# Causal attention: queries and keys from bf16 triples in 128-row tiles to rounded-fp32 pairs in 64-row tiles, with masks, maxima and value products rearranged

## The diff under test

q and k become two parts in the rounded-fp32 type (FP32R), and three products of parts (hi·hi, hi·lo, lo·hi) are stacked: 48 rows, and one more for the maximum. Even heads stand at partitions 0 to 63, odd heads at 64 to 127. The block attention keeps its code under another name. In the projection the bf16 splits on ScalarE and GpSimd go away: TensorE transposes the fp32 rows, ScalarE writes the rounded part, VectorE the difference.

```diff
-                for k in range(12):
-                    a, f = divmod(k, 4)
-                    last = pe.transpose(pP[k // 6][:, k % 6, :], parts[:, n % 4, a, f * P:(f + 1) * P], IDB[:, :])
+                    for f in range(4):
+                        last = pe.transpose(pP[n % 2][:, f, :], qk[:, n % 2, f * P:(f + 1) * P], IDF[:, :])
...
-                act.activation(PB[:, k % 2, 6:12, i * P:(i + 1) * P], pP[1], ACT.Copy).then_inc(pba_ready, 1)
+                    act.activation(PB[:, k % 2, 0:4, i * P:(i + 1) * P], pP[n % 2], ACT.Copy).then_inc(pba_ready, 1)
...
-                dve.tensor_copy(PB[:, k % 2, 0:6, i * P:(i + 1) * P], pP[0]).then_inc(pbd_ready, 1)
+                    dve.wait_ge(pba_ready, n + 1)
+                    dve.tensor_tensor(PB[:, k % 2, 4:8, i * P:(i + 1) * P], pP[n % 2],
+                                      PB[:, k % 2, 0:4, i * P:(i + 1) * P].bitcast(FP32), ALU.subtract).then_inc(pbd_ready, 1)
```

In the causal attention (new function attend_causal):

```diff
+        stk = sb("stk", [P, NPAR, 2, HG // 2, T], FP32R)
+        pM = [PS[:, 2 * i:2 * i + 2, :] for i in range(2)]
+        pS = [PS[:, i, :] for i in (4, 5, 6)]
...
-                        dve.reduce_max(mx[:, par, TC * (2 * p + x) + i, k:k + 1], s[:, 0:w], AX.X).then_inc(m_got, 1)
+                dve.wait_ge(m_put, n + 1)
+                dve.reduce_max(mx[:, (NC * g + c) % 2, 2 * p:2 * p + 2, i, k], pM[n % 2][:, :, 0:w], AX.X).then_inc(m_got, 1)
...
+                for x in range(2):
+                    r = rows_of(x, R_MAX)
+                    last = pe.matmul(out[:, x, 0:w], stk[r, g % NPAR, 0, p, qt * P:(qt + 1) * P],
+                                     stk[r, g % NPAR, 1, p, k * QC:k * QC + w], start=True, stop=k != c)
+                if k == c:
+                    for x in range(2):
+                        r = rows_of(x, P // 2)
+                        pe.matmul(out[:, x, w - P:w], HV[r, 0, :], MQ[r, 0, :], start=False, stop=False)
+                    for x in range(2):
+                        r = rows_of(x, P // 2)
+                        last = pe.matmul(out[:, x, w - P // 2:w], HV[r, 1, :], MQ[r, 1, P // 2:P], start=False, stop=True)
...
-                    rows = slice(0, ROWS[e % 2])
-                    last = pe.matmul(o[:, off:QC], stk[rows, g % NPAR, 1, e, kt * P:(kt + 1) * P],
+                    rows = rows_of(e % 2, R_MAX + 1)
+                    last = pe.matmul(pS[n % 3][:, off:QC], stk[rows, g % NPAR, 1, e // 2, kt * P:(kt + 1) * P],
...
+                for heads in ((0, 1), (2,), (3,)):
+                    if 0 <= s < NS * GG:
+                        score(s, heads)
+                    if heads != (3,):
+                        item()
+                while len(items) > 1:
+                    item()
+                if 0 <= s - PVLAG < NS * GG:
+                    weigh(s - PVLAG)
+                item()
```

More of the change, by code:

```diff
@@ L34 @@
 LEAD_B = 21
+PARTS_Q = [0, 0, 1]
+PARTS_K = [0, 1, 0]
+R_BASE = [0, 64]
+R_MAX = 3 * D
 TERMS = [[0, 0, 1, 1, 0, 2], [0, 1, 0, 1, 2, 0]]
@@ L78, in project_phase @@
         qk = sb("qk", [P, 2, 2 * C], FP32)
-        r1 = sb("r1", [P, 2, 2 * C], FP32)
-        parts = sb("parts", [P, 4, 3, 2 * C], BF16)
-        PB = sb("PB", [P, 2, 12, QC], BF16)
         IDF = sb("IDF", [P, P], FP32)
         IDB = sb("IDB", [P, P], BF16)
+        if causal:
+            PB = sb("PB", [P, 2, 8, QC], FP32R)
+        else:
+            r1 = sb("r1", [P, 2, 2 * C], FP32)
+            parts = sb("parts", [P, 4, 3, 2 * C], BF16)
+            PB = sb("PB", [P, 2, 12, QC], BF16)
         st = sb("st", [P, N, 6], FP32)
@@ L104, in project_phase @@
         pV = [PS[:, i, 0:C] for i in (4, 5)]
-        pP = [PS[:, i, :].bitcast(BF16)[:, 0:6 * P].rearrange("p (n t) -> p n t", n=6) for i in (6, 7)]
+        if causal:
+            pP = [PS[:, i, :].rearrange("p (n t) -> p n t", n=4) for i in (6, 7)]
+        else:
+            pP = [PS[:, i, :].bitcast(BF16)[:, 0:6 * P].rearrange("p (n t) -> p n t", n=6) for i in (6, 7)]
         consts = sem("consts")
@@ L134, in project_phase @@
         LQ = 6 if causal else 2
-        LP = LQ + 3
+        LP = LQ + (2 if causal else 3)
         NSTAT = 2 if causal else 1
@@ L161, in _ @@
                 sp.wait_ge(pba_ready, TC * (k + 1))
-                sp.dma_start(pt[b].rearrange("n p t -> p n t")[:, :, c * QC:(c + 1) * QC], PB[:, k % 2, :, :])\
+                sp.dma_start(pt[b].rearrange("n p t -> p n t")[:, :, c * QC:(c + 1) * QC],
+                             PB[:, k % 2, :, :].bitcast(FP32) if causal else PB[:, k % 2, :, :])\
                   .then_inc(pt_stored[k % 2], 16)
@@ L188, in total @@
                 if n >= 2:
-                    pool.wait_ge(hi_ready, n - 1)
-                    pool.wait_ge(r1_ready, n - 1)
+                    pool.wait_ge(pt_done, n - 1)
                 pool.tensor_tensor(qk[:, n % 2, :], ra[:, n % 2, :], rb[:, n % 2, :], ALU.add).then_inc(qk_ready, 1)
             if causal:
-                total(0)
-            for n in range(N + 1):
+                for n in range(N):
+                    total(n)
+            for n in range(0 if causal else N + 1):
                 if n < N:
@@ L202, in _ @@
                         .then_inc(r1_ready, 1)
-                if causal and n + 1 < N:
-                    total(n + 1)
                 if n:
@@ L236, in evacuate, with values @@
                 last.then_inc(ht_ready, 1)
+            def values(n):
+                act.wait_ge(qkv_done, n + 1)
+                act.activation(V[:, n, :, 0:D], pV[n % 2].rearrange("p (h d) -> p h d", h=H), ACT.Copy).then_inc(v_ready, 1)
             def high(n):
-                if causal:
-                    act.wait_ge(qkv_done, n + 1)
-                    act.activation(V[:, n, :, 0:D], pV[n % 2].rearrange("p (h d) -> p h d", h=H), ACT.Copy).then_inc(v_ready, 1)
                 act.wait_ge(qk_ready, n + 1)
@@ L255, in parts_out @@
                     act.wait_ge(pt_stored[k % 2], 16 * (k // 2))
-                act.activation(PB[:, k % 2, 6:12, i * P:(i + 1) * P], pP[1], ACT.Copy).then_inc(pba_ready, 1)
+                if causal:
+                    act.activation(PB[:, k % 2, 0:4, i * P:(i + 1) * P], pP[n % 2], ACT.Copy).then_inc(pba_ready, 1)
+                else:
+                    act.activation(PB[:, k % 2, 6:12, i * P:(i + 1) * P], pP[1], ACT.Copy).then_inc(pba_ready, 1)
             def root(k, i):
@@ L271, in _ @@
                     evacuate(s)
-                if 0 <= s - LQ < N:
+                if causal and 0 <= s - LQ < N:
+                    values(s - LQ)
+                if not causal and 0 <= s - LQ < N:
                     high(s - LQ)
-                if 0 <= s - LQ - 1 < N:
+                if not causal and 0 <= s - LQ - 1 < N:
                     middle(s - LQ - 1)
@@ L378, in parts_out @@
                     dve.wait_ge(pt_stored[k % 2], 16 * (k // 2))
[L379 removed]
+                if causal:
+                    dve.wait_ge(pba_ready, n + 1)
+                    dve.tensor_tensor(PB[:, k % 2, 4:8, i * P:(i + 1) * P], pP[n % 2],
+                                      PB[:, k % 2, 0:4, i * P:(i + 1) * P].bitcast(FP32), ALU.subtract).then_inc(pbd_ready, 1)
+                else:
+                    dve.tensor_copy(PB[:, k % 2, 0:6, i * P:(i + 1) * P], pP[0]).then_inc(pbd_ready, 1)
             dve.wait_ge(consts, N_CONST)
@@ L436, in transpose_parts @@
             def transpose_parts(n):
[L437 to L440, removed]
-                for k in range(12):
-                    a, f = divmod(k, 4)
-                    last = pe.transpose(pP[k // 6][:, k % 6, :], parts[:, n % 4, a, f * P:(f + 1) * P], IDB[:, :])
+                if causal:
+                    pe.wait_ge(qk_ready, n + 1)
+                    if n >= 2:
+                        pe.wait_ge(pbd_ready, n - 1)
+                    for f in range(4):
+                        last = pe.transpose(pP[n % 2][:, f, :], qk[:, n % 2, f * P:(f + 1) * P], IDF[:, :])
+                else:
+                    pe.wait_ge(lo_ready, n + 1)
+                    if n:
+                        pe.wait_ge(pbd_ready, n)
+                        pe.wait_ge(pba_ready, n)
+                    for k in range(12):
+                        a, f = divmod(k, 4)
+                        last = pe.transpose(pP[k // 6][:, k % 6, :], parts[:, n % 4, a, f * P:(f + 1) * P], IDB[:, :])
                 last.then_inc(pt_done, 1)
@@ L454, in _, with attend_blocks @@
                     transpose_parts(s - LP)
-def attend_phase(nc, PS, V, causal, pt, mask_q, mask_k, identf, identb, m_dram, y_out, early=(), cleared=None):
+def attend_blocks(nc, PS, V, pt, mask_q, mask_k, identf, identb, m_dram, y_out):
     ctx = ExitStack()
     with ctx:
-        ph = Phase(nc, ctx, "TB" if causal else "TA")
+        ph = Phase(nc, ctx, "TA")
         sb, sem = ph.sb, ph.sem
         GG = B * NG
[L469 to L474, removed]
+        E = 1
+        STEPS = [(c, TC * c + i, i * P) for c in range(NC) for i in range(TC)]
```

(67 more changed lines are left out.)

319 lines of the change are left out of this document (296 added, 23 removed).

## The program it belongs to

```
x = x + attn32(layernorm(x))                 # bidirectional attention in blocks of 32 rows, 16 heads of 16
# causal layer: B=2, T=2048, C=256, 16 heads, D=16
h = conv3(layernorm(x)); q, k, v = split(h @ attn_w); q, k = rope(q), rope(k)
scores = einsum('bqhd,bkhd->bhqk', q, k) / sqrt(D)
scores = where(causal, scores, -1e30)
y = einsum('bhqk,bkhd->bqhd', softmax(scores), v); x = x + y @ proj_w
x = x + moe(x)                               # router picks one of 4 experts per row
```

## The kernel as it stood

| what | value |
|---|---|
| median of 3 runs | 2241.18 us (2238.77 to 2243.62) |
| span of the profiled execution | 2239.4 us |
| PE, DVE, ACT, POOL busy in the span | 1813.8, 1231.4, 993.0, 372.4 us |
| row maxima of the causal attention, L687 | 1280 instructions, 693.3 us busy |
| exponentials of the causal attention, L660 | 1280 instructions, 608.4 us busy |
| first maxima, by windows of 20 us | from about 720 us |
| last exponentials, by windows of 20 us | to about 1675 us |
| ACT and DVE busy in 1640 to 1660 us | 16.68 and 0.68 us |
| projection, 560 to 650 us: DVE, POOL, ACT, PE busy | 75.50, 54.10, 43.45, 63.47 us |

### Profiler output for the unedited kernel

The page is one execution under the profiler, slowest core; times in us unless marked ns, Lnnn a source line. Parts: engine busy times, 40 slices in busy tenths (PEclk is TensorE's granted clock), DMA queues, the critical chain, the costliest instruction groups (busy, mean ns, idle before and its releaser), DMA issues. The chain is left out here.

```text
span 2239.4 us, 33438 instructions
## 1 busy us (share of the span) xinstructions
PE 1813.8 (81%) x12012; PEld 858.1 (38%) x12012; DVE 1231.4 (55%) x2659; ACT 993.0 (44%) x1989; POOL 372.4 (17%) x381
## 2 busy tenths in 40 slices
PE   6945777716773699999999999999988539999998
PEld 4632333403442132323232323232327526666665
DVE  5724434248871987888787878787806302112221
ACT  3531333413452166666676767676673301111111
POOL 3661000034566000000000000000000230000000
PEclk9977999958896599999999999999998569999999
DMA  3359788360435521607050404040007451111110
GB/s 126 114 129 132 95 107 117 38 185 11 150 132 131 74 81 19 158 14 154 7 94 4 65 4 64 4 65 4 8 6 236 135 105 36 34 36 36 35 36 18
DMA packets 183269, 167.72 MB, mean 75 GB/s; under 512 B 97825, under 2 KB 156961, under 8 KB 182082
## 3 DMA queue, kind: packets, MB, share of 16 engines
q1 hardware_dynamic: 172866, 149.73, 32.2%
q0 software_dynamic: 8080, 13.14, 2.5%
q10 hardware_dynamic: 2160, 2.70, 0.4%
HBM read 101.52 MB, written 64.39 MB: 74 GB/s over the span
## 5 line engine op out<-in xcount | busy, mean ns | idle before, releaser
L687 DVE TENSOR_REDUCE mxTB<-PS 128x1 f32<-128x512 f32 (+3 forms) x1280 | 693.3, 603 | 187.0 <-PE PS L765 93.9
L660 ACT ACTIVATE PRTB<-PS 128x512 f32<-128x512 f32 (+3 forms) x1280 | 608.4, 537 | 277.0 <-PE PS L810 156.3
L810 PE MATMUL PS<-stkTB 128*128 128x512 bf16 (+7 forms) x1280 | 379.9, 353 | 4.3 <-ACT PRTB L660 3.6
L839 PE MATMUL PS<-PRTB,V 128*17 128x512 f32 (+3 forms) x2560 | 296.0, 534 | 31.6 <-ACT OTTB L668 31.6
L759 PE MATMUL PS<-stkTB 64*128 64x512 bf16 (+3 forms) x1280 | 237.0, 367 | 39.9 <-DVE mxTB L687 20.3
L1231 PE MATMUL PS<-WV,xTD 128*128 x560 | 249.0, 598 | 0.9 <-DVE xTD L1183 0.9
L759 PEld LDWEIGHTS PS<-stkTB 64*128 64x128 bf16 x1280 | 61.8, 93 | 337.0 <-DVE mxTB L687 230.2
L1201 DVE TENSOR_TENSOR uD<-sgD,PS 128x1024 f32<-128x1024 f32 x35 | 42.7, 1221 | 258.7 <-PE PS L1231 258.7
L810 PEld LDWEIGHTS PS<-stkTB 97*128 97x128 bf16 (+1 forms) x1280 | 112.5, 97 | 181.8 <-ACT PRTB L660 125.0
L1231 PEld LDWEIGHTS PS<-WV,xTD 128*128 128x128 f32 x560 | 104.9, 192 | 120.1 <-issue 120.0
L691 DVE TENSOR_REDUCE mxTA<-PS 128x4 f32<-128x512 f32 x128 | 81.8, 687 | 113.9 <-PE PS L774 111.2
(11 more groups left out here) (166 smaller groups left out, 2238.4 us busy)
## 6 DMA issues: line engine op xcount, KB each, us to landing
stkTA<-ptA_dram SPq DMA_DIRECT2D x192, 128.0 KB, 11.1
stkTB<-ptB_dram SPq DMA_DIRECT2D x192, 128.0 KB, 9.8
ptA_dram<-PBPA SPq DMA_DIRECT2D x8, 1536.0 KB, 6.2
ptB_dram<-PBPB SPq DMA_DIRECT2D x8, 1536.0 KB, 6.0
xs_dram<-ZRTB SPq DMA_DIRECT2D x5, 1795.5 KB, 19.4
xsD<-xs_dram SPq DMA_DIRECT2D x35, 256.5 KB, 2.7
WV<-wv_dram SPq DMA_DIRECT2D x4, 2048.0 KB, 12.0
XPA<-x_dram SPq DMA_DIRECT2D x8, 512.0 KB, 9.6
```

What stands on the lines that cost most here:

```text
L660: act.activation(PR[:, n % NP, off:QC], pS[n % 3][:, off:QC], ACT.Exp).then_inc(e_done, 1)
L687: dve.reduce_max(mx[:, par, TC * (2 * p + x) + i, k:k + 1], s[:, 0:w], AX.X).then_inc(m_got, 1)
L810: last = pe.matmul(o[:, off:QC], stk[rows, g % NPAR, 1, e, kt * P:(kt + 1) * P], stk[rows, g % NPAR, 0, e, c * QC + off:(c + 1) * QC], sta ...
L839: last = pe.matmul(o, V[:, NT * b + kt, HG * hg + j, :], pr, start=first, stop=end)
```

## Expected

TensorE's program order paced the causal attention; VectorE was to limit it afterwards. From 2241 us, 165 off the attention (175 less 10 given back) and 5 off the projection gave about 2071 us, range 2030 to 2165.

## Measured

The kernel now needs 1.5% more time.

The kernel after the change takes 2280.18 us (median of 4 runs, 2269.65 to 2284.99) against 2241.22 us before (2238.77 to 2243.62): a ratio of 1.0153, 95% interval 1.0119 to 1.0187. It is slower, where 2071 us had been forecast. The profiled execution has a span of 2280.0 us, 40.6 us over that of before. The ratios and their intervals here are estimated from the single executions and can differ by a few tenths of a per cent from the quotient of the medians. Executions over 1.5% above the fastest of the same kernel, two of the ten of one later kernel, count as a slower state of the chip and are left out.

A forecast was written before the change was run, and what follows sets the result against it.

The forecast's parts named there:

- the sum: Whole kernel: 2241 us before, less 165 for the causal attention and 5 for the projection, about 2071 us.
- 165 + 5 us less: Causal attention 175 us less, 10 given back for ScalarE and VectorE waiting on one another through TensorE; projection 5 us less.
- TensorE needs about 0.9 to 1.1 plus 1.0 us a step and stops being the limit: Causal attention: a full step falls from some 3 us on TensorE if rounded fp32 streams like bf16; VectorE then limits.
- the 175 us taken off for it: Causal attention: 780 us against 955, from some 730 us paced by VectorE, then about 50 with ScalarE finishing alone.
- VectorE as the limit, at 730 us of work and waits for the stage: Causal attention: 637 us of maxima after merging, about 45 for results and small steps, with 7% waiting.
- Rounded-fp32 operands were taken to cost what bf16 costs: Causal attention, scores and maxima: assumed that a rounded-fp32 column streams like a bf16 one.
- The cost of switching between tile shapes: Causal attention before: about 0.1 us lost per switch between 64-row pair and full-height product, nearly ten times a full step.
- the sum of some 3 us: Causal attention before, a 512-column step: four scores and two pairs of maxima at 0.32 us each, plus 1.0 of values.
- Merging two maxima into one instruction: VectorE in the causal attention: saves 640 times 0.09, 57 us of 693, leaving 637.
- the 5 us forecast for the projection: Projection: GpSimd and ScalarE lose two operations per tile, VectorE, the busiest, keeps one of like size; 5 us less.
- The feared other side: Causal attention: rounded fp32 streams at a quarter of bf16 rate, step 4.4 us, kernel about 2480 us; slower given 0.09.

## Afterwards

### Why the prediction was wrong

**The main cause of the slowdown stood in no term of the sum: where a DRAM tensor lies.** The sum held only the attention and the projection, 165 + 5 us less. The change also makes two DRAM tensors larger, and xs_dram, declared behind them, moves. Writes into it then take far longer: the last scatter of rows before the experts took 45.97 us instead of 7.21 in the chain that ended last. The kernel before with only the room of those two tensors enlarged, same instructions and same bytes moved, took 2290.5 us against 2231.4 on the same chip, and its scatter 43.7 us. The changed kernel with xs_dram declared in front of the two took 2232.6 us, scatter 11.2 us, on a chip where the kernel before took 2231.4. So the place in DRAM accounts for all of the loss that can be told from noise: a ratio to before of 1.0153 became 1.0027 (interval 0.9990 to 1.0064). Why one address is slow and another isn't stays open; only three places were tried. The miss of 209 us is this loss of 39 and the 170 us that the sum took off for attention and projection: the first block of value products comes 34.9 us earlier than before, but the last one 3.1 us later.

**The step that failed in the sum is "TensorE needs about 0.9 to 1.1 plus 1.0 us a step and stops being the limit", and the 175 us taken off for it.** This counted columns. They do stream as assumed, a pair of rounded-fp32 products 0.24 us behind the last one. Yet a clean full step, one with no other wait in it, took 2.59 us at the full clock, against 2.71 before. It is a loop of waits: value block 0.98 us, from the first scores to the first exponential 0.54, from there until the fourth score gets that exponential's bank 0.65, from the fourth score to the next value block 0.42. Three score banks serve four heads, so the fourth score, and the values behind it in TensorE's program, wait for the first exponential. With that exponential cut to half its width, which leaves out part of the softmax, the third term fell to 0.44 and the step to 2.38 us. With the products reading only the upper halves as bf16, the second and fourth terms fell by 0.1 us each and the step took 2.39.

The loop doesn't hold every step: of 89 full-width steps with the halved exponential, 36 got shorter, and the mean fell by 2%. In 38 of 200 full-width steps TensorE waits for VectorE's maxima before it gets to the values; these take 3.46 us on the mean, as much as before (3.45). The forecast had VectorE as the limit, at 730 us of work and waits for the stage; the trace shows it as the limit in such steps. What holds the remaining ones wasn't separated.

The forecast had 175 us from this stage; at the full clock it gave 25 (265 of its 319 blocks, the times from one block of value products to the next, in 713.9 us instead of 738.9), which would be some 30 us for all of them, an estimate by proportion.

**Rounded-fp32 operands were taken to cost what bf16 costs.** Per column they do. A load of 128 columns takes 182 to 188 ns at the full clock where bf16 takes 93 to 98 in the median, and the first product behind a block of values holds the array 0.50 instead of 0.40 us. Reading only the upper halves as bf16, which leaves out the low bits, took 2182.3 us: a ratio to before of 0.9757, where the kernel as changed has 1.0153, with some 7% less per block at the full clock. Part of that gain is the clock, 69 us at 1.2 GHz in this stage instead of 167. The Trainium skill, page "TensorE: Matmul & The Clock Gate", section "Weight-path perf modes — Fast Weight Load (FWL) and DoubleRow", says that the fast load is on for 128 weights of a type other than FP32. The traces agree for bf16, and show rounded fp32 on the side of fp32: the plain fp32 weights of the experts, also 128 columns, load in 190 ns.

**The cost of switching between tile shapes was read rightly.** In the kernel before, a full-height product behind a pair of half-height ones started 0.32 us after it, one of the same kind 0.22. A full step there has five to seven such switches in the steps looked at, not nearly ten, but the sum of some 3 us didn't use that count, and its full-width blocks did take 2.92 us on the mean. The Trainium skill, page "TensorEngine Tiling (Array Packing)", section "Tiling Modes", says that a change of the tiling mode drains the array, and this trace agrees with it as far as 0.1 us more per switch can show. Most switches are gone, but with the waits above a clean step became only 0.12 us shorter. Moving the values back behind the second score, where they stood before, made it far worse: 2437 us, and 2.83 us for the step of 2.59.

**The clock was taken for granted.** Before, the stage ran wholly at 2.4 GHz. After, TensorE fell to 1.2 GHz ten times between 925 and 1645 us, for 7 to 34 us each; with the first 17 us of the stage, before the clock rose, that makes 167 us. The two longest waits for DMA (in blocks of 14.1 and 7.1 us) stand at two of the falls; others, as the one at 1174 us, come without any such wait. The blocks touched by the lower clock took 216.3 us instead of 153.3, more than twice what the blocks at the full clock gained. With xs_dram in front the two waits were gone, and such blocks still cost 214.6 instead of 156.3 us; 185 us ran at 1.2 GHz, 47 of them at the start, since the stage now begins before the clock has risen. Adding products of zeros, 512 columns per head at most, brought the granted clock from 0.95 to 1.00 between 780 and 1600 us and the kernel from a ratio of 1.0027 to one of 0.9918 (0.9885 to 0.9951), though each full step got 0.1 us longer. Even then the stage took 912.5 us in the profiled execution, 20 more than before; what the kernel gains there over before, 8 us, comes from a start 27.5 us earlier. So it is how much TensorE has to do, and not the operand type or the DMA traffic, that cost the new attention its clock: with more work it kept it, and with bf16 operands it lost it too (69 us of the stage). Whether the columns or the shorter waits made the difference stays open.

**Smaller terms.** Merging two maxima into one instruction took 39 us off VectorE's busy time (693.3 to 654.0), not 57, and nothing off the path. The start was better than the 5 us forecast for the projection: the first value block came at 746.8 instead of 781.7 us. Of this, only the total is known; it wasn't taken apart, and in the other traces of kernels with the same new projection it lies anywhere from 728.9 to 754.1 us.

**The feared other side** (a quarter of the bf16 rate, about 2480 us) didn't happen. A pair of rounded-fp32 products followed the last one after 0.24 us. The kernel ended slower for reasons that the forecast hadn't listed.

### What to carry to other kernels

When a change resizes a DRAM tensor, look at the transfers of all tensors declared behind it, also in stages that the diff doesn't touch; and test a slow one by padding the old kernel. Before counting an engine's columns, walk one step through its buffers: with fewer banks than producers per step, the sum of latencies round the loop is a floor under the step, and the other engine's banks set a second one. A TensorE made faster than its consumers can lose its clock, and then useless work may pay.

### What the runs showed of the hardware

- The same 32 scatters of 128 rows of 2,052 bytes had a median from issue to landing of 6.4 us at one DRAM address, 23.7 to 26.5 at a second and 6.8 to 8.6 at a third.
- TensorE's clock fell to 1.2 GHz without a long idle stretch in front: before the fall at 1174 us it was busy for 1.94, 1.63 and 1.39 us of three stretches of 2 us. Products of zeros held it up: with them none of the 83 us at 1.2 GHz between 780 and 1600 us was left.
- Rounded fp32 at 512 columns streams about as fast as bf16 (0.24 us from one product to the next, against 0.22 to 0.24), and loads weights half as fast (183 against 93 ns).
